# GIN's own term in the adjacency's diagonal, two constants summed off TensorE, 128-row distance products and new orders in a four-layer graph network

### What is the reference?

```python
# layer 0: seven relations (A, A, shift, and the three transposes, identity); max over them
HW  = einsum('bnf,rfo->rbno', x, W[:, :F]) + einsum('rd,rdo->ro', W_edges, W[:, F:])[:, None, None, :]
AHW = einsum('rbnm,rbmo->rbno', A, HW)
x = layernorm(x + max(AHW, axis=0) + b)
# layer 1: GCN, twice, and a skip GCN
x = layernorm(x + lrelu(gcn(bn(lrelu(gcn(bn(x), adj, w1, b1))), adj, w2, b2)) + gcn(bn(x), adj, w_skip, b_skip))
# layer 2: GIN
h = (1.0 + eps) * x + einsum('bnm,bmd->bnd', adj, x)
x = layernorm(x + relu(h @ W1 + b1) @ W2 + b2)
# layer 3: two convolutions over the nodes (1 and 17 taps), a kernel of distances, a GRU
s = x @ w_se.T + b_se;  sq = sum(s * s, -1)
A = exp(-(sq[:, :, None] + sq[:, None, :] - 2.0 * einsum('bnd,bmd->bnm', s, s))) * adj
x_nmp = einsum('bnm,bmd->bnd', A, relu(x @ w_msg.T + b_msg))
x = layernorm(x + gru(concat([x_conv, x_nmp]), x))
```

### What was edited?

GIN's own term, (1 + eps) times the identity, is added by GpSimd to the diagonal tiles of the transposed adjacency, whose hi and lo parts are written anew once the second GCN product of that graph has read them; the products with a diagonal matrix go. GpSimd adds GIN's second bias to x2 ahead of the residual sum, in place of a product with ones. The last relation's constant is subtracted from the other relations' constants and added to the bias that all share, so the rank product has six blocks of columns, not seven. The products of the distances take 128 rows of which 36 are in use and the others zero, not 36 rows. The stages on all four engines stand in a new order, and the ScalarE instruction that opens the exponential's table stands ahead of the first reset gate, not at the start.

```diff
-ROW_AT, COL_AT, ONE_AT = 0, 64, 20
+ROW_AT, COL_AT, ONE_AT = 0, 64, 32
+NRANK = (NREL - 1) * C
+            b.at_diag, b.hi_diag, b.lo_diag = (
+                part[:].rearrange("p a b -> p (a b)").rearrange("p (t m) -> p t m", t=T)[:, :, 0:P]
+                for part in (at_in, at_hi, at_lo))
+            b.own = two[:, 1].rearrange("p (t c) -> p t c", t=T)
-            b.left_rows, b.right_rows = own("left_rows", [KD, N], BF16), own("right_rows", [KD, N], BF16)
+            b.dist_rows = own("dist_rows", [P, 2, N], BF16)
+            b.left_rows, b.right_rows = b.dist_rows[:, 0], b.dist_rows[:, 1]
...
             # GpSimd
+            def distance_zeros(g):
+                nc.gpsimd.memset(graph[g].dist_rows[:], 0.0).then_inc(s["memsets_done"], 1)
...
                 step(p.tensor_scalar(diagonal[:], ident_f, own_gain[:], None, ALU.mult))
-                stepped()
-                step(p.tensor_copy(diagonal_pair[0][:], diagonal[:]))
-                stepped()
-                lo_part(diagonal_pair[1][:], diagonal[:], diagonal_pair[0][:]).then_inc(s["diag_done"], 1)
+            def own_terms(g):
+                b = graph[g]
+                for loaded in at_loaded[g]:
+                    pool.wait_ge(loaded, 16)
+                pool.wait_ge(s["edge_psum"], 2)
+                step(p.tensor_scalar(b.own, b.at_diag, SW, 1.0, ALU.mult, ALU.mult))
+                stepped()
+                own_at[g] = step(p.tensor_tensor(b.own, b.own, diagonal[:].unsqueeze(1).to_broadcast([P, T, P]), ALU.add))
+            def own_terms_hi(g):
+                b = graph[g]
+                pool.wait_ge(s["p2_psum"], g + 1)
+                pool.wait_ge(pool_step, own_at[g])
+                own_at[g] = step(p.tensor_copy(b.hi_diag, b.own))
+            def own_terms_lo(g):
+                b = graph[g]
+                pool.wait_ge(pool_step, own_at[g])
+                lo_part(b.lo_diag, b.own, b.hi_diag).then_inc(s["diag_done"], 1)
+            def relation_bias():
+                pool.wait_ge(s["rel_b_loaded"], 16)
+                pool.wait_ge(s["rel_rows_done"], 3)
+                step(p.tensor_tensor(rel_b, rel_b, last_const[:].unsqueeze(1).to_broadcast([P, T, C]), ALU.add))
+                stepped()
+            def gin_bias():
+                pool.wait_ge(s["rel_b_loaded"], 16)
+                step(p.tensor_scalar(gin_b2, gin_b2, SX, 1.0, ALU.mult, ALU.mult))
+            def x2_and_bias(g):
+                b = graph[g]
+                pool.wait_ge(s["x2_lo_done"], g + 1)
+                stepped()
+                p.tensor_tensor(b.x2, b.x2, gin_b2.unsqueeze(1).to_broadcast([P, T, C]), ALU.add)\
+                    .then_inc(s["x_bias_done"], 1)
...
             # ScalarE
+            def relation_last():
+                last, rows = graph[1].bank[3][:, 2 * C:3 * C], slice(ONE_AT, ONE_AT + 2)
+                act.wait_ge(s["edge_psum"], 2)
+                act.wait_ge(s["rel_rows_done"], 1)
+                hi_from(tiles(rows_f[rows, 0:4 * C]), last[rows].unsqueeze(1).to_broadcast([2, T, C]), -SW)\
+                    .then_inc(s["rel_rows_done"], 1)
+                hi_from(last_const[:], last, 1.0).then_inc(s["rel_rows_done"], 1)
...
             # VectorE: edge_product
+                dve.wait_ge(s["edge_scaled"], 2)
+                v.tensor_tensor(edge_sb[:, 4:6], edge_sb[:, 4:6], edge_sb[:, 6:7].to_broadcast([REL, 2, C]),
+                                ALU.subtract).then_inc(s["edge_scaled"], 1)
             # VectorE: y3
+                dve.wait_ge(s["x_bias_done"], GRAPHS + g + 1)
...
             # TensorE: relations
-                rest(second[:, 0:3 * C], sum_rows, rank_rel[:, 4 * C:])
+                rest(second[:, 0:2 * C], sum_rows, rank_rel[:, 4 * C:])
             # TensorE: gin_aggregate
-                pe.wait_ge(s["diag_done"], 1)
+                pe.wait_ge(s["diag_done"], g + 1)
-                for t in range(T):
-                    hi_times(tile(b.bank[2], t), b.x2_pair[0][:, t], (diagonal_pair[0][:], diagonal_pair[1][:]))
             # TensorE: gin_aggregate_lo
-                for t in range(T):
-                    rest(tile(b.bank[2], t), b.x2_pair[1][:, t], diagonal_pair[0][:], False)
             # TensorE: gin_out
-                bias_product(tiles(b.bank[3]), "gin2", T)
             # TensorE: distances
-                nc.tensor.matmul(b.bank[2 + t % 2], b.left_rows[:, t * P:(t + 1) * P], b.right_rows[:], start=True,
+                nc.tensor.matmul(b.bank[2 + t % 2], b.left_rows[:, t * P:(t + 1) * P], b.right_rows, start=True,
```

The orders, cut to the places that the prediction speaks of:

```diff
             # GpSimd
-                (constants,), (idents,), (vectors,), (gin_diagonal,), (x_and_bias, 0), (gcn_fold,), (x_and_bias, 1),
-                (w_gcn_lo,), (norm_power, 0, 0), (norm_power, 1, 0), (weights_lo, 3), (weights_lo, 4),
-                (weights_lo, 5), (sums_of_taps, 0), (weights_lo, 6), (sums_of_taps, 1), (hidden_lo_first, 0),
-                (hidden_lo_first, 1), (h1_sum, 0), ...
+                (constants,), (idents,), (vectors,), (distance_zeros, 0), (distance_zeros, 1), (relation_bias,),
+                (gin_diagonal,), (gcn_fold,), (x_and_bias, 0), (w_gcn_lo,), (own_terms, 0), (weights_lo, 3),
+                (norm_power, 0, 0), (x_and_bias, 1), (norm_power, 1, 0), (own_terms, 1), (gin_bias,),
+                (own_terms_hi, 0), (weights_lo, 4), (own_terms_lo, 0), (sums_of_taps, 0), (own_terms_hi, 1),
+                (x2_and_bias, 0), (hidden_lo_first, 0), (own_terms_lo, 1), (sums_of_taps, 1), (weights_lo, 5),
+                (x2_and_bias, 1), (hidden_lo_first, 1), (weights_lo, 6), (h1_sum, 0), ...
             # TensorE, start
-                (warm_up, 4), (warm_up, 4), (warm_up, 2), (edge_terms,), (adjacency_x, 0, 0), (warm_up, 2),
-                (transpose_x, 0), (warm_up, 2), (adjacency_x, 0, 1), (transpose_a, 0), (adjacency_x, 0, 2), ...
+                (warm_up, 4), (warm_up, 4), (warm_up, 2), (warm_up, 2), (edge_terms,), (transpose_x, 0),
+                (adjacency_x, 0, 0), (adjacency_x, 0, 1), (transpose_a, 0), (transpose_a, 1), (transpose_a, 2),
+                (warm_up, 2), (transpose_a, 3), (adjacency_x, 0, 2), ...
             # TensorE, GIN and the convolutions
-                (gin_aggregate_lo, 1), (gin_hidden, 1), (transpose_x3, 0), (gin_hidden_lo, 1), (conv1, 0),
-                (conv1_lo, 0), (features, 0), (gin_out, 1), (conv2_odd, 0), (gin_out_lo, 1), (conv2_even, 0), ...
+                (gin_aggregate_lo, 1), (gin_hidden, 1), (gin_hidden_lo, 1), (transpose_x3, 0), (gin_out, 1),
+                (conv1, 0), (conv1_lo, 0), (features, 0), (gin_out_lo, 1), (conv2_odd, 0), (conv2_even, 0), ...
             # VectorE: w_back_lo makes the lo parts of GIN's, conv1's and the features' weights
-                ... (x2, 0), (x2_lo, 0), (p2_lo, 1), (w_back_lo, 0), (agg_lo, 0), ..., (y2_stats, 1, 1),
-                (w_back_lo, 1), ..., (norm_root, 0, 2, 7), (w_back_lo, 2), (x3_last, 0), (agg_lo, 1),
-                (tap_sums_lo, 0), (tap_sums_lo, 1), (x3T_lo, 0), (w_back_lo, 7), (hidden_lo_last, 1), ...
+                ... (p2_lo, 0), (w_back_lo, 0), (y2_sum, 0, 0), ..., (norm_root, 0, 1, 7), (w_back_lo, 1),
+                (x2, 0), (x2_lo, 0), (skip_sum, 1), (w_back_lo, 2), (p2_lo, 1), (agg_lo, 0), ...,
+                (x3_last, 0), (x3T_lo, 0), (hidden_lo_last, 1), (tap_sums_lo, 0), ...
```

More of the change, by code:

```diff
@@ L81 @@
 NB = BCOLS["gin2"][1]
+NROW = BCOLS["se"][1]
 NBIAS = NB + N
@@ L375, in bias_rows_load @@
                 rows = slice(ONE_AT, ONE_AT + 2)
-                sp.dma_start(bias_sb[rows, 0:NB], biases[rows, 0:NB]).then_inc(s["bias_rows_loaded"], 16)
+                sp.dma_start(bias_sb[rows, 0:NROW], biases[rows, 0:NROW]).then_inc(s["bias_rows_loaded"], 16)
             def rel_b_load():
-                sp.dma_start(bias_sb[:, NB:], biases[:, NB:]).then_inc(s["rel_b_loaded"], 16)
+                sp.dma_start(bias_sb[:, NROW:], biases[:, NROW:]).then_inc(s["rel_b_loaded"], 16)
             def store(g, half):
@@ L400, in _ @@
         def _(pool):
-            steps = [0]
+            steps, own_at = [0], {}
             def step(ins):
@@ L788, in left_rows @@
                 act.wait_ge(s["featT_psum"], g + 1)
-                hi_from(graph[g].left_rows[:], graph[g].bank[3].bitcast(BF16)[0:KD, 0:N], 1.0)\
+                act.wait_ge(s["memsets_done"], MEMSETS + g + 1)
+                hi_from(graph[g].left_rows[0:KD], graph[g].bank[3].bitcast(BF16)[0:KD, 0:N], 1.0)\
                     .then_inc(s["left_done"], 1)
@@ L858, in _ @@
[L858 to L862, removed]
@@ new lines, in _ @@
+                (x_hi, 1), (a_hi_last, 0), (ax_hi, 0), (w_back_hi, 0), (bias_rows,), (w_rel_hi,), (sum_rows, 0),
+                (atx_hi, 0), (a_hi_last, 1), (w_back_hi, 1), (at_hi, 1, 1), (w_back_hi, 2), (w_back_hi, 3),
+                (atx_hi, 1), (w_gcn_hi,), (sum_rows, 1), (ax_hi, 1), (bias_rows_hi,), (w_back_hi, 4),
```

(63 more changed lines are left out.)

164 lines of the change are left out of this document (57 added, 107 removed).

### What did one profiled run look like?

The page is one execution under the profiler, slowest core; times in us unless marked ns, Lnnn a source line. Parts: engine busy times, 40 slices in busy tenths (PEclk is TensorE's granted clock), DMA queues, the critical chain, the costliest instruction groups (busy, mean ns, idle before and its releaser), DMA issues.

```text
span 125.5 us, 2315 instructions; the slowest of 8 cores (123.9 to 125.5 us)
## 1 busy us (share of the span) xinstructions
PE 110.0 (88%) x770; PEld 67.7 (54%) x770; DVE 96.5 (77%) x272; ACT 77.8 (62%) x175; POOL 53.9 (43%) x103
## 2 busy tenths in 40 slices
PE   6929999999999999999867789999999999999510
PEld 2305864565655545635543349885678555468300
DVE  1345799999999978797999984949644498579992
ACT  4038497972408458569586589078999564365452
POOL 8009880840141040552940007894799985000000
PEclk9985599999999999999999999999999999999975
DMA  0989999950000000000000000000000000000014
GB/s 19 178 222 315 285 296 322 347 190 11 0 3 8 0 0 0 0 0 0 5 0 0 0 0 8 0 0 0 0 5 0 0 0 5 0 0 0 0 48 122
DMA packets 4991, 7.50 MB, mean 60 GB/s; under 512 B 482, under 2 KB 2786, under 8 KB 4852
## 3 DMA queue, kind: packets, MB, share of 16 engines
q1 hardware_dynamic: 4980, 7.36, 19.7%
HBM read 6.83 MB, written 0.52 MB: 59 GB/s over the span
## 4 chain that ended last, share of the span: by engine, by line
PE 63%; DVE 17%; ACT 5%; DMA 5%; POOL 3%; issue 2%; SPq 1%; ACTq 0%; DVEq 0%
PE psum L1351 20%; PE psum L1341 7%; PE psum L1342 6%; PE psum L1346 5%; PE psum L1347 5%; DMA row<-in_x_dram 5%; PE psum L1429 3%; DVE stats L1002 2%; PE psum L1388 2%; PE psum L1372 2%; PE psum L1335 2%; DVE row L1066 2%; PE psum L1337 2%; PE psum L1336 2%; PE psum L1757 1%
## 5 line engine op out<-in xcount | busy, mean ns | idle before, releaser
L1346 PE MATMUL psum<-h_hi,w_hi 128*128 128x256 f16 (+1 forms) x52 | 11.8, 273 | 0.0
L1347 PE MATMUL psum<-h_hi,w_lo 128*128 128x256 f16 (+1 forms) x52 | 11.7, 272 | 0.0
L417 POOL TENSOR_TENSOR w_lo<-w_raw,w_hi 128x512 f16<-128x512 f32 (+2 forms) x5 | 6.2, 1247 | 12.8 <-ACT w_hi L601 7.3
L695 ACT ACTIVATE pair_hi<-row,shift,rstd 128x128 f16<-128x128 f32 x16 | 6.6, 482 | 6.4 <-POOL shift L499 5.1
L1341 PE MATMUL psum<-at_hi,pair_hi 128*128 128x512 f16 x24 | 9.1, 380 | 1.2 <-ACT pair_hi L695 0.7
L417 POOL TENSOR_TENSOR a_lo<-a_in,a_hi 128x512 f16<-128x512 f32 x8 | 9.5, 1219 | 0.5 <-ACT a_hi L601 0.5
L1351 PE MATMUL psum<-at_hi,pair_lo 128*128 128x512 f16 x32 | 9.2, 379 | 0.0
L1342 PE MATMUL psum<-at_lo,pair_hi 128*128 128x512 f16 x24 | 9.1, 379 | 0.0
L1066 DVE TENSOR_REDUCE row<-psum 128x128 f32<-128x896 f32 x8 | 8.6, 1081 | 0.4 <-PE psum L1351 0.2
L1187 DVE SCALAR_TENSOR_TENSOR a_in<-psum,at_in 128x512 f32<-128x512 f32 x8 | 5.4, 684 | 3.4 <-ACT psum L795 3.3
L1372 PE MATMUL psum<-zeros 128*128 128x512 f16 x16 | 6.9, 585 | 1.2 <-DVE zeros L902 1.2
(11 more groups left out here) (259 smaller groups left out, 361.1 us busy)
## 6 DMA issues: line engine op xcount, KB each, us to landing
w_raw<-in_weights_dram SPq DMA_DIRECT2D x1, 1088.0 KB, 15.5
at_in<-in_adjT_dram SPq DMA_DIRECT2D x4, 256.0 KB, 6.5
a_in<-in_adj_dram SPq DMA_DIRECT2D x2, 512.0 KB, 9.7
at_in<-in_adjT_dram SPq DMA_DIRECT2D x2, 512.0 KB, 10.9
w_raw<-in_weights_dram SPq DMA_DIRECT2D x1, 642.0 KB, 12.2
row<-in_x_dram SPq DMA_DIRECT2D x2, 256.0 KB, 8.6
out_dram<-row SPq DMA_DIRECT2D x4, 128.0 KB, 2.0
w_raw<-in_weights_dram SPq DMA_DIRECT2D x1, 448.0 KB, 11.6
```

What stands on the lines that cost most here:

```text
L417: return nc.gpsimd.tensor_tensor(dst, src, hi, ALU.subtract)
L695: nc.scalar.activation(dst[:, t], src[:, t], ACT.Identity, scale=b.rstd[k][:, t:t + 1], bias=b.shift[k][:, t:t + 1]).then_inc(s[done], 1)
L1346: nc.tensor.matmul(dst, weights[0], hi, start=start, stop=False)
L1347: nc.tensor.matmul(dst, weights[1], hi, start=False, stop=False)
```

### What were the times without the change?

| | before |
|---|---|
| time, median of 3 runs | 127.74 us (127.13 to 128.56) |
| span of the profiled execution, slowest of its cores | 125.5 us (cores 123.9 to 125.5) |
| TensorE busy | 110.0 us (88%) |
| VectorE busy | 96.5 us (77%) |
| ScalarE busy | 77.8 us (62%) |
| GpSimd busy | 53.9 us (43%) |
| chain that ended last: TensorE, VectorE, ScalarE, DMA, GpSimd | 63%, 17%, 5%, 5%, 3% |
| mean granted clock of TensorE, core 6 | 0.955 |

### Did it help?

The kernel now needs 6.8% more time.

| | before | after |
|---|---|---|
| time, median of the compared runs | 127.44 us (127.13 to 128.56) | 135.79 us (135.56 to 137.16) |
| ratio, with its 95% interval | | 1.068 [1.061, 1.075]: slower |
| profiled execution: time; span of its slowest core | span 125.5 us | 135.6 us; span 133.8 us (cores 130.0 to 133.8) |
| mean granted clock of the profiled core | 0.955 | 0.944 |

Ratios compare only executions in which neither die was slowed. A fourth execution moves the median before from 127.74 to 127.44 us. The change costs 8.4 us. The first two parts of the page after: the span, and the busy us, share and instructions of each engine.

A forecast was written before the change was run, and what follows sets the result against it. The prediction took TensorE's own stream to set most of the time, with VectorE leading at 60 to 80 us. Sum: 127.7 - 2.2 - 0.7 - 0.3 + 0.6 = 125.1 us, range 122.8 to 127.8.

The forecast's parts named there:

- TensorE's own stream sets most of the time, and VectorE leads at 60 to 80 us: Whole span: TensorE busy 88%; at 60 to 80 us it idles 2.3 and 1.2 us, VectorE busy 9.5 of ten.
- 2.2 us for TensorE work removed: TensorE: diagonal products 1.3 us, GIN's output bias products 0.5, relation rows 0.4; together 2.2 us saved.
- 0.7 us for VectorE's moves: Tap sums' lo parts later, a weight's lo part earlier: 0.7 us of TensorE's 3.5 idle won.
- 0.3 us won by the reordered stages: Reordered conv2, gates and tail: together worth 0.3 us.
- the new start nothing: New order at the kernel's start: taken to be worth nothing.
- Most finds room: GpSimd's added passes, about 16 us, mostly fit its idle time; 0.6 us charged for some close ahead of conv2 weights' lo parts.
- The way to the other side: GpSimd delivers last conv2 weights or second graph's diagonal late at 69 to 78 us: 3.6 us added, ending at 128.7 us.

### Why was the prediction wrong?

The main cause of the measured 8.4 us is the new order of the stages. With the computation of before and all the new lists the kernel took 136.1 us against 127.2, 8.9 us more for the very same instructions; the whole change took 135.8. Both halves of the orders lose: with new lists only up to the first norm 4.1 us, with new lists only behind it 6.1 us. The computation costs time too in the old lists (132.25 us, 5.1 us more). Under the new ones its gain and its cost nearly cancel: without GpSimd's own-term and GIN bias passes the changed kernel took 133.64 us, 2.5 less than the orders alone, and with them 135.8, 2.2 more again. In the prediction's terms that is -2.5 for TensorE's work, +2.2 for GpSimd's passes and +8.9 for the orders, 8.6 us together.

What the new lists do is hold up VectorE, and TensorE waits for it: VectorE's share of the chain grew from 17% to 38%. Both engines were nearly full before (at 20 to 60 us TensorE was busy 9.7 to 10.0 us of every ten and VectorE 8.0 to 9.8). Two mechanisms show in the trace of the changed kernel.

First, GpSimd passes now stand where VectorE normalizes. A normalizing set of four passes took 1.1 us before; three of them took 2.0, 2.5 and 2.9 us after, each with a GpSimd pass on SBUF beside it, and all 20 passes together 9.7 us against 5.6; of these 4.1 us, 2.6 come with the orders alone. The third set reaches TensorE: it waited 1.5 us for the second graph's x2 lo part, which follows that set, and 0.2 us before. Twelve GpSimd passes on scratch that nothing waits for, added to the kernel before, raised the same group to 8.2 us and cost the kernel 5.2 us. The Trainium skill's "GPSIMD Engine Reference", section "1. Specifications", calls GpSimd's SBUF interfaces "Shared with VectorE (contention with DVE instructions in a 2-port perf mode or with two SBUF inputs)". By that rule, the trace agrees: the passes that grew read and write SBUF, with one input (341 to 542 ns on average) or two, as a lo part of 1024 columns (1216 to 1565 ns), while a lo part that reads one input from PSUM kept its time (678 ns on average in both kernels, one of them at 33.37 us beside a GpSimd pass of 0.61 us). In which mode a pass ran, the trace doesn't tell.

Second, VectorE's own list lets it wait at the norms. A maximum of the second graph, 1.0 us, moved from behind the first variance to ahead of it; it used to fill the time in which GpSimd makes rstd. VectorE's idle time ahead of the normalizing passes rose from 0.4 to 2.0 us, and it rose so in the run with the orders alone too (2.1), but not with the computation alone or the spare passes (0.4 both). Behind GIN, the second graph's normalizing set now comes ahead of the first graph's residual sum: stretched from 1.1 to 2.9 us, it delayed GIN's first variance, 5.9 us late one milestone earlier, to 8.8 us late.

The start can be followed step by step in the two traces: the first relation product began at 25.64 us instead of 24.15 (0.7 us of it spent waiting for a weight's lo part from VectorE), a residual sum beside an own-term pass took 1.61 us instead of 0.55, and the maximum took 1.0 us ahead of the variance: 1.5 + 1.1 + 1.0 = 3.6 us, which is the lateness of the first variance. The third comes from the lists, and most of the first (with the orders alone that product began 0.9 us late); the second comes from the computation. The orders alone were 2.8 us late at the first variance, the computation alone 1.1; what else is in the 2.8 wasn't followed.

The steps of the prediction in turn:

- That TensorE's own stream sets most of the time, and VectorE leads at 60 to 80 us. The first half is right for the kernel before (TensorE held 63% of the chain); the second holds at 60 to 70 us (9.5 us against 7.7), while at 70 to 80 us TensorE was the busier one (8.8 against 7.7). VectorE busy 9.5 us of ten meant that it had no room for anything that lengthens its passes; the prediction used that only to ask what TensorE would wait for.
- 2.2 us for TensorE work removed. This held. The matmuls went, 770 to 744, and the bias product's wait of 1.1 us with them, and under the new lists the kernel without this work, and without the passes that replace it, took 2.5 us less (133.64 against 136.1). The 0.22 us of a 512-column product, one factor of the sum, isn't in the rows that it points to, but it is in the same chain. With GpSimd's passes in place only 0.3 us of the gain are left (135.8).
- 0.7 us for VectorE's moves. The tap sums' lo parts left the chain as foreseen, but TensorE's idle time at 60 to 80 us grew from 3.5 to 5.4 us.
- 0.3 us won by the reordered stages, "the new start nothing". This is the step that failed, and the largest miss: the start cost 4.1 us alone, the rest 6.1. Together they cost 8.9. The prediction priced the few places it had looked at and took all other moves as neutral.
- "Most finds room" for GpSimd's 16 us, at 0.6 us. This failed as well. GpSimd had the room, 4.2 and 3.6 us busy of ten at 60 to 80 us; VectorE, up to 9.5 us busy of ten, hadn't. Taking the own-term and GIN bias passes out of the change gave back 2.2 us, not 0.6, and twelve spare passes in the kernel before cost 5.2 us.
- The way to the other side, late conv2 weights or a late diagonal. TensorE shows no such wait in the changed kernel. It does arise when GpSimd alone gets the new list (2.8 us at the conv2 weights, 135.9 us in all), and in the old lists with the new computation as a wait of 2.2 us for GIN's hidden lo part. A range up to 127.8 us held none of it.

The lower clock has a price of its own but isn't the main cause. On the profiled core the granted clock is 0.90 at 70 to 80 us and 0.93 in the next ten, where it was 1.00. That bounds its part on this core at 10 x 0.10 + 10 x 0.07 = 1.7 us, an estimate. Three other cores of the same execution (1, 4 and 7) kept 1.00 from 50 to 100 us and still spanned 130.0, 132.6 and 131.8 us, 6.1 to 8.5 us more than the same cores in the kernel before (123.9, 124.1 and 124.7). The run with only the new start kept 1.00 from 60 to 90 us and lost 4.1 us. In the other runs of the orders the clock weighs more: with the orders alone the slowest core had 0.83 from 70 to 90 us, at most 3.4 of the 8.9 us. With the new lists only behind the first norm the slowest core had 0.91, 0.84 and 0.90 from 60 to 90 us, at most 3.5 of the 6.1; there two cores that kept 1.00 spanned 127.5 and 128.7 us, the others 129.2 to 131.8. These bounds are estimates too. Why the clock fell on some cores and not on others stays open.

What stays open: how much of the 8.9 us of the orders is stretched passes, how much is list order and how much the lower clock that followed. No run had the new orders with no passes colliding. In the run with the orders alone the stretch in the normalizing passes is 2.6 us and the idle ahead of them 1.7 us more; how much of either reached the end isn't shown, and the remainder is spread over many moves and wasn't taken apart. Giving GpSimd's list alone, or the other three alone, cost about 8 us each, so the parts by engine don't add, and such a split can't settle it.

### What carries over to other kernels?

An idle engine whose instructions hold up a full one is no free place: before work goes to GpSimd, look at what VectorE does at that moment, and keep GpSimd passes away from the sets that both are released into by the same event. An order is a change like any other and wants its own run, cut at a point in time rather than by engine, since here each part of the engines' lists cost, against the other engines' old lists, nearly what all of them cost together. Where one engine waits on a short round trip through another, here rstd, count what its list holds to fill that wait, and what an added instruction ahead of it delays.

### What did the runs show of the hardware?

A VectorE pass beside a GpSimd pass doesn't slow down in proportion; it waits for the other's instruction to end, as far as the times tell. The timeline of VectorE after, for passes of 16 columns, and GpSimd's beside it:

```profile
18.06 0.96 DVE L1062 TENSOR_SCALAR sum_cols<-sums 128x16 f16<-128x16 f32 x1 [0.86 <-ACT at_hi L658]
19.06 0.17 DVE L1064 SCALAR_TENSOR_TENSOR sum_cols<-sums,sum_cols 128x16 f16<-128x16 f32 x1
```

```profile
17.15 1.84 POOL L472 MEMSET dist_rows<- 128x1024 bf16 x2
```

The first pass takes 0.17 us otherwise (168 ns before); here it took 0.96 and ended at 19.02 us, when the memsets ended (18.99). What it lost follows what was left of GpSimd's work, not its own length: 0.79 us lost with 0.93 left. The residual sum at 33.96 us, with 1.20 us left of GpSimd's pass, lost 1.06. Both times the loss is 0.14 us less than the rest. The Trainium skill's "SBUF — State Buffer", section "Who interferes with whom", has the rule "only the shared port pair causes contention, and it's an exclusive lock". By that rule a pass waits for the whole rest of the other engine's instruction and then runs at its full rate, and this trace agrees up to these 0.14 us: 0.79 us of waiting and 0.17 of work. Statistics over SBUF didn't suffer: at 76.83 us four of them took 0.87 us beside a GpSimd sum of 1.27 us that had started at 76.28, as long as before (0.86 and 0.87).
